# Second convolution's stage of a two-layer metaformer kernel in a new order, with four row buffers, and the first convolution's weights split by quarter

## What was changed

In the second convolution's stage: GpSimd issues the gathers of images 4 to 7 all ahead of the first scatter. The rows to scatter have four buffers instead of two, with two semaphores for their landing, and a scatter waits for the one two images before. The gate multiplies tokens that are not normalised: a matrix product subtracts the mean over channels from the gate's weights once, and VectorE multiplies the logits with the reciprocal deviation. So the tokens are turned straight after the convolution is added. `route` runs one image earlier, at the end of `images`; VectorE places image b-2 while ScalarE takes the root for image b-1; the normalised input of the convolution has two buffers, as have its statistics; ScalarE splits the second mixture's weights ahead of the normalisation of image b+2, and takes that norm's root before it copies the second half of the convolution. Loop indices are plain numbers.

At the start: the convolution's weights are split quarter by quarter as they arrive, the edge rows with their quarter. ScalarE zeroes five tiles that GpSimd zeroed; GpSimd zeroes the others ahead of its iotas. VectorE makes the constants (`constants`) after the norm of tile 3 instead of ahead of the first norm.

```diff
@@ -331,6 +338,7 @@
     PAIRS = [(a, b) for a in range(NS) for b in range(NS) if abs(a - b) <= 1]
     POOL_PAIRS = (1, 4, 7)
 
+    HI_ORDER = [x for a in range(NS) for x in (*(p for p in PAIRS if p[0] == a), a)]
     EDGES = [(0, 0, 1, NG), (KW - 1, NS - 1, 0, NG - 1)]
 
     def quad(q):
@@ -356,6 +364,9 @@
 
     def part(ap):
         return ap.bitcast(F32)
+
+    def hi_count(x):
+        return HI_ORDER.index(x) + 1
 
 
 
@@ -389,6 +400,10 @@
                 tile(4 * j + i, j + i // 4, i % 4)
         for n in range(NT0 - 4, NT0 + 2):
             tile(n, n // 4, n % 4)
+
+    def rows_free(eng, b):
+        if b >= 4:
+            eng.wait_ge(scat[b % 2], 16 * NG * (b // 2 - 1))
 
...
@@ -600,6 +617,12 @@
 
         @block.gpsimd
         def _(pool):
+            for t in (wmH, wmL):
+                nc.gpsimd.memset(part(t[:]), 0.0).then_inc(zeroed, 1)
+            for t in (xH, xL):
+                nc.gpsimd.memset(part(t[:, :, :, 0:1]), 0.0).then_inc(zeroed, 1)
+                nc.gpsimd.memset(part(t[:, :, :, TP - 1:TP]), 0.0).then_inc(zeroed, 1)
+
             numbered = Chain(pool, iotas, 0)
...
@@ -623,21 +646,15 @@
             nc.gpsimd.memset(fill[:, 0:ROW - 1], 0.0).then_inc(fill_ok, 1)
             nc.gpsimd.memset(fill[:, ROW - 1:ROW].bitcast(I32), FAR).then_inc(fill_ok, 1)
 
-            for t in (wmH, wmL, weS, *eS, *eL):
-                nc.gpsimd.memset(part(t[:]), 0.0).then_inc(zeroed, 1)
-            for t in (xH, xL):
-                nc.gpsimd.memset(part(t[:, :, :, 0:1]), 0.0).then_inc(zeroed, 1)
-                nc.gpsimd.memset(part(t[:, :, :, TP - 1:TP]), 0.0).then_inc(zeroed, 1)
-
-            pool.wait_ge(zeroed, 11)
+            pool.wait_ge(zeroed, 6)
             for n, i in enumerate(POOL_PAIRS):
                 a, b = PAIRS[i]
-                pool.wait_ge(cwH_ok, i + 1)
+                pool.wait_ge(cwH_ok, hi_count((a, b)))
                 nc.gpsimd.tensor_tensor(main_w(wmL, a, b), main_raw(a, b), part(main_w(wmH, a, b)),
                                         ALU.subtract).then_inc(pool_cwL, 1)
                 pool.wait_ge(pool_cwL, n + 1)
             for q in range(2, NS):
-                pool.wait_ge(cwH_ok, len(PAIRS) + q + 1)
+                pool.wait_ge(cwH_ok, hi_count(q))
                 nc.gpsimd.tensor_tensor(edge_w(q), edge_raw(q), part(edge_w(q)), ALU.subtract).then_inc(weL_ok, 1)
                 pool.wait_ge(weL_ok, q - 1)
 
@@ -691,7 +708,7 @@
                 if b >= 2:
                     pool.wait_ge(back_in[b % 2], images_back(b - 2))
                 if h:
-                    pool.wait_ge(x2_ok, b - HALF + 1)
+                    pool.wait_ge(x2_ok, 2 * (b - HALF + 1))
                 for k in range(2):
                     for g in range(NG):
...
@@ -700,18 +717,20 @@
                             bounds_check=(h + 1) * TH * N - 1, oob_is_err=False).then_inc(back_in[b % 2], 16)
 
             def rows_away(b):
-                p = b % 2
+                p = b % 4
                 if b == 0:
                     pool.wait_ge(slots_filled, 16 * E)
-                else:
-                    pool.wait_ge(scat, 16 * NG * b)
+                if b >= 2:
+                    pool.wait_ge(scat[b % 2], 16 * NG * (b // 2))
+                pool.wait_ge(xn4_ok[0], b + 1)
+                pool.wait_ge(xn4_ok[1], b + 1)
                 pool.wait_ge(rows_ok, b + 1)
                 pool.wait_ge(slot_ok, b + 2)
                 for g in range(NG):
                     nc.gpsimd.indirect_dma_start(
                         out=slots, out_offset=bass.IndirectOffsetOnAxis(ap=slot[:, p, g:g + 1], axis=0),
                         in_=rows[p][:, g, :], in_offset=None, bounds_check=SLOTS - 1,
-                        oob_is_err=False).then_inc(scat, 16)
+                        oob_is_err=False).then_inc(scat[b % 2], 16)
 
             for h in range(2):
                 pool.wait_ge(scat0[h], 16 * 2 * NG * HALF)
@@ -721,13 +740,9 @@
                 rows_back(b)
             for q in range(2):
                 pool.wait_ge(ys_out[q], 16 * (NT0 // 2))
-            rows_back(4)
-            rows_back(5)
-            rows_away(0)
-            rows_back(6)
-            rows_away(1)
-            rows_back(7)
-            for b in range(2, NB):
+            for b in range(HALF, NB):
+                rows_back(b)
+            for b in range(NB):
                 rows_away(b)
 
...
@@ -774,14 +789,19 @@
                 nc.scalar.activation(xH[:, g, :, 1:TP - 1], xn1[:], ACT.Copy).then_inc(xH_ok, 1)
 
             act.wait_ge(consts_ok, 1)
+            for t in (weS, *eS, *eL):
+                flat = t[:].rearrange("p a b c -> p (a b c)" if t is weS else "p b t -> p (b t)")
+                nc.scalar.activation(flat, nought[0:flat.shape[0], 0:1].to_broadcast(flat.shape), ACT.Copy).then_inc(zeroed_act, 1)
             tiles_hi(0)
 
-            act.wait_ge(zeroed, 3)
-            for a, b in PAIRS:
-                act.wait_ge(raw_in[a], 16)
-                nc.scalar.activation(main_w(wmH, a, b), main_raw(a, b), ACT.Copy).then_inc(cwH_ok, 1)
-            for q in range(NS):
-                nc.scalar.activation(edge_w(q), edge_raw(q), ACT.Copy).then_inc(cwH_ok, 1)
+            act.wait_ge(zeroed, 1)
+            act.wait_ge(zeroed_act, 5)
+            for x in HI_ORDER:
+                if x in PAIRS:
+                    act.wait_ge(raw_in[x[0]], 16)
+                    nc.scalar.activation(main_w(wmH, *x), main_raw(*x), ACT.Copy).then_inc(cwH_ok, 1)
+                else:
+                    nc.scalar.activation(edge_w(x), edge_raw(x), ACT.Copy).then_inc(cwH_ok, 1)
             for g in range(1, 3):
                 tiles_hi(g)
...
@@ -868,15 +888,18 @@
             by_tiles(act, tile)
 
 
+            def std_3(b):
+                std(var3, b + 1, 0, std3, lnb3[b % 2])
+
             def norm3(b):
-                std(var3, b + 1, 0, std3, lnb3)
                 act.wait_ge(shift3, b + 1)
-                if since(b, 1):
-                    act.wait_ge(tr3_ok, 2 * b)
+                if b >= 2:
+                    act.wait_ge(tr3_ok, 2 * (b - 1))
                 for t in range(NG):
-                    i = nc.scalar.activation(xn3[:, t, :], X[:, t, ds(b, 1), :].rearrange("p o c -> p (o c)"), ACT.Identity,
-                                             bias=lnb3[:, 8, t:t + 1], scale=lnb3[:, 7, t:t + 1])
-                i.then_inc(xn3_ok, 1)
+                    i = nc.scalar.activation(xn3[b % 2][:, t, :], X[:, t, b, :], ACT.Identity,
+                                             bias=lnb3[b % 2][:, 8, t:t + 1], scale=lnb3[b % 2][:, 7, t:t + 1])
+                    if t % TPB == TPB - 1:
+                        i.then_inc(xn3_ok, 1)
...
@@ -897,27 +920,24 @@
                     cbuf[:, TPB * h:TPB * (h + 1)].rearrange("p g s h -> p (g s h)"), ps[:, 2 + h, :],
                     ACT.Copy).then_inc(cb_ok, 1)
 
-            def chan4(b, bank=6):
+            def chan4(b):
                 for h in range(2):
                     act.wait_ge(tr4_ok, 2 * b + h + 1)
-                    if since(b, 1):
+                    if b:
                         act.wait_ge(gate1_ok, b)
-                    nc.scalar.activation(xc4[:, TPB * h:TPB * (h + 1), :], ps[:, bank + h, :].rearrange(
+                    nc.scalar.activation(xc4[:, TPB * h:TPB * (h + 1), :], ps[:, 4 + h, :].rearrange(
                         "p (g t) -> p g t", t=P), ACT.Copy).then_inc(xc4_ok, 1)
 
-            def row_copies(b, p):
+            def row_copies(b):
                 act.wait_ge(x3_ok, 2 * b + 2)
-                if since(b, 2):
-                    act.wait_ge(scat, 16 * (NG * (b - 1)))
-                nc.scalar.activation(rows[p][:, :, C:2 * C], X[:, :, ds(b, 1), :].rearrange("p g o c -> p g (o c)"),
-                                     ACT.Copy).then_inc(rows_ok, 1)
-
-            def norm4(b, p):
+                rows_free(act, b)
+                nc.scalar.activation(rows[b % 4][:, :, C:2 * C], X[:, :, b, :], ACT.Copy).then_inc(rows_ok, 1)
+
+            def norm4(b):
                 act.wait_ge(shift4, b + 1)
-                if since(b, 2):
-                    act.wait_ge(scat, 16 * (NG * (b - 1)))
+                rows_free(act, b)
                 for t in range(TPB, NG):
-                    i = nc.scalar.activation(rows[p][:, t, 0:C], X[:, t, ds(b, 1), :].rearrange("p o c -> p (o c)"),
+                    i = nc.scalar.activation(rows[b % 4][:, t, 0:C], X[:, t, b, :],
                                              ACT.Identity, bias=lnb[:, 8, t:t + 1], scale=lnb[:, 7, t:t + 1])
                 i.then_inc(xn4_ok[1], 1)
 
@@ -933,19 +953,21 @@
                     std(var4, b, 1, std4)
                 if has(0):
                     conv_copy(b, 0)
+                if has(-1):
+                    chan4(b - 1)
                 if has(1):
                     image_hi(b + 1, 1 - p)
                 if has(-1):
-                    row_copies(b - 1, 1 - p)
```

(201 more changed lines are left out.)

33 lines of the change are left out of this document (11 added, 22 removed).

## What the kernel has to compute

```python
def reference(x, ...):
    x = x + _L0_conv_ref(_ln_c(x), ...)            # convolution over (batch, row, column), batch norm, PReLU
    t = _to_tokens(x)
    t = t + _L0_ffn_ref(_ln_t(t), ...)             # 8 experts, top 2
    x = _from_tokens(t, x)
    x = x + _L1_conv_ref(_ln_c(x), L1_conv_w)      # 3x3, weights -1/0/+1, NHWC
    t = _to_tokens(x)
    t = t + _L1_ffn_ref(_ln_t(t), ...)             # 8 experts, top 1, with a capacity
    return _from_tokens(t, x)

def _L1_ffn_ref(h, gate_w, gate_b, w1, b1, w2, b2):
    C = max(1, math.ceil(1.25 * T / E))
    x = h.reshape(T, D)
    logits = x @ gate_w + gate_b
    probs = jax.nn.softmax(logits, axis=-1)
    idx = jnp.argmax(probs, axis=-1)
    prb = jnp.take_along_axis(probs, idx[:, None], axis=1)[:, 0]
    one_hot = jax.nn.one_hot(idx, E, dtype=jnp.float32)
    pos = (jnp.cumsum(one_hot, axis=0) * one_hot).sum(-1).astype(jnp.int32) - 1
    kept = pos < C
    buf = jnp.zeros((E, C, D), dtype=h.dtype).at[idx, where(kept, pos, C)].set(x, mode='drop')
    hmid = jax.nn.relu(jnp.einsum('ecd,edf->ecf', buf, w1) + b1[:, None, :])
    ybuf = jnp.einsum('ecf,efd->ecd', hmid, w2) + b2[:, None, :]
    ...

def _ln_c(v, eps=1e-06):
    m = jnp.mean(v, axis=-1, keepdims=True)
    s = jnp.var(v, axis=-1, keepdims=True)
    return (v - m) / jnp.sqrt(s + eps)
```

## Baseline

| | us |
|---|---|
| median of 3 runs | 854.62 (853.29 to 858.36) |
| the profiled execution: time / span | 858.45 / 856.6 |
| first convolution's first matmul starts | 43.81 |
| last row store of the first mixture on the chain: start, length | 445.72, 2.48 |
| first matmul of the second convolution starts | 463.98 |
| all scatters landed, the first load of the second mixture starts | 664.50 |
| busy of the span: TensorE / VectorE / ScalarE / GpSimd | 594.1 / 598.3 / 489.2 / 523.0 (69 / 70 / 57 / 61%) |
| busy from 446 to 664.5, VectorE | 134.4 of 218.5 |
| mean granted TensorE clock, 0.50 is 1.2 GHz and 1.00 is 2.4 GHz | 0.838 over the span; 0.68 to 0.91 in the stretches from 446 to 638 |

### Profiler output for the unedited kernel

One profiled execution on the slowest core, in us unless ns is written; L12 is line 12 of the kernel. 1 busy time (PEld: TensorE's weight loads), 2 busy tenths in 40 slices (PEclk: granted clock), 3 DMA queues, 4 the chain that ended last, 5 costly groups with the idle time before them and its releaser, 6 DMA issues.

```text
span 856.6 us, 12356 instructions
## 1 busy us (share of the span) xinstructions
PE 594.1 (69%) x2805; PEld 461.2 (54%) x2805; DVE 598.3 (70%) x1719; ACT 489.2 (57%) x864; POOL 523.0 (61%) x524
## 2 busy tenths in 40 slices
PE   0079992443447999999984897674851699889970
PEld 0055652443435777787763686563640477667750
DVE  7799616889855777777664777674852288889891
ACT  0833215565517897798974566454540377777750
POOL 7344510377777778167777747776346047777775
PEclk9989995555559999999996978887965699999995
DMA  9926679944439999789963355552661614445410
GB/s 208 199 63 167 175 198 301 321 101 144 140 112 293 324 312 322 236 279 320 333 233 87 123 197 177 172 153 88 223 178 50 155 63 132 135 143 153 126 38 12
DMA packets 122580, 153.88 MB, mean 180 GB/s; under 512 B 16340, under 2 KB 90299, under 8 KB 121376
## 3 DMA queue, kind: packets, MB, share of 16 engines
q1 hardware_dynamic: 108352, 124.85, 49.9%
q0 software_dynamic: 13984, 28.46, 10.4%
q10 hardware_dynamic: 192, 0.02, 0.0%
HBM read 80.42 MB, written 70.42 MB: 176 GB/s over the span
## 4 chain that ended last, share of the span: by engine, by line
PE 37%; DVE 22%; issue 11%; ACT 10%; POOL 9%; DMA 6%; SPq 3%; POOLq 0%; DVEq 0%; ACTq 0%
PE banks L1461 9%; PE banks L1463 7%; PE banks L1462 7%; PE banks L1467 6%; POOL slots_scratch L711 4%; POOL rows_back L697 3%; PE banks L1524 3%; DMA tile_rows<-l_rows_scratch 3%; PE banks L1495 2%; PE banks L1494 2%; DVE ln_stats L1054 2%; DMA slots_scratch<-rows_out,slot 2%; DVE l_hidden_lo L1398 2%; DVE l_z_neg L1414 2%; ACT conv_w_hi L782 2%
## 5 line engine op out<-in xcount | busy, mean ns | idle before, releaser
L671 POOL DMA_INDIRECT l_rows_scratch<-rows,slots x128 | 129.1, 1009 | 76.9 <-issue 76.6
L697 POOL DMA_INDIRECT rows_back<-l_y_scratch,y_rows_of_tokens x128 | 136.3, 1065 | 62.6 <-issue 38.4
L747 POOL DMA_INDIRECT out_x<-l_out,rows_rest x80 | 87.0, 1087 | 26.1 <-issue 26.1
L711 POOL DMA_INDIRECT slots_scratch<-rows_out,slot x64 | 63.8, 997 | 55.4 <-ACT rows_out L912 21.3
L850 ACT ACTIVATE hidden<-banks,tile_w 128x512 f32<-128x512 f32 x92 | 63.3, 689 | 24.0 <-PE banks L1463 15.7
L1231 DVE TENSOR_TENSOR tile_x_lo<-banks,tile_x_hi 128x512 fp32r<-128x512 f32 x46 | 31.8, 692 | 57.1 <-ACT tile_x_hi L841 57.1
L1596 PE MATMUL banks<-image_hi,conv_w_sign 128*128 128x512 f32 x144 | 66.0, 458 | 2.6 <-DVE image_lo L1299 2.6
L1398 DVE TENSOR_TENSOR l_hidden_lo<-l_hidden,l_hidden_hi 128x512 fp32r<-128x512 f32 (+1 forms) x96 | 61.0, 636 | 5.5 <-ACT l_hidden_hi L982 5.4
L1596 PE MATMUL banks<-image_lo,conv_w_sign 128*128 128x512 f32 x144 | 63.9, 443 | 0.0
L1254 DVE TENSOR_TENSOR hidden_lo<-hidden,hidden_hi 128x512 fp32r<-128x512 f32 x92 | 62.5, 720 | 0.9 <-ACT hidden_hi L859 0.9
L1000 ACT ACTIVATE l_hidden<-banks,l_biases 128x512 f32<-128x512 f32 (+1 forms) x96 | 59.7, 622 | 4.9 <-PE banks L1463 4.2
(11 more groups left out here) (263 smaller groups left out, 1905.1 us busy)
## 6 DMA issues: line engine op xcount, KB each, us to landing
tile_w<-l_weights_scratch SPq DMA_DIRECT2D x46, 518.0 KB, 5.3
tile_rows<-l_rows_scratch SPq DMA_DIRECT2D x46, 272.0 KB, 6.0
l_y_scratch<-y_rows SPq DMA_DIRECT2D x46, 256.0 KB, 5.2
slots_scratch<-empty_row SPq DMA_DIRECT2D x8, 1290.0 KB, 15.0
l_weights_scratch<-l_w_split SPq DMA_DIRECT2D x16, 512.0 KB, 4.1
l_w_parts<-l_weights_scratch SPq DMA_DIRECT2D x8, 1024.0 KB, 5.7
rows_norm<-slots_scratch SPq DMA_DIRECT2D x8, 640.0 KB, 4.6
conv_w_raw<-in_L_conv_weight SPq DMA_DIRECT2D x4, 1152.0 KB, 16.8
```

The costliest lines, as they stand in the source:

```text
L671: nc.gpsimd.indirect_dma_start(out=xs, out_offset=bass.IndirectOffsetOnAxis(ap=pos[:, k, b, g:g + 1], axis=0), in_=rowb[:, b, g, :], in_of ...
L697: nc.gpsimd.indirect_dma_start(out=back[:, b % HALF, k, g, :], out_offset=None, in_=ys[0:(h + 1) * TH * N, :], in_offset=bass.IndirectOffs ...
L711: nc.gpsimd.indirect_dma_start(out=slots, out_offset=bass.IndirectOffsetOnAxis(ap=slot[:, p, g:g + 1], axis=0), in_=rows[p][:, g, :], in_o ...
L747: nc.gpsimd.indirect_dma_start(out=out_rows, out_offset=bass.IndirectOffsetOnAxis(ap=rB[q][:, k0 + t, C + 1:C + 2].bitcast(U32), axis=0), ...
```

## Timing with the edit

The kernel now needs 4.7% less time.

| | before | changed |
|---|---|---|
| median, us | 854.91 | 818.66 |
| ratio of the changed kernel to the one before | | 0.953 (0.9495 to 0.9565) |
| span of the profiled execution, us | 856.6 | 818.1 |
| first product of the first convolution | 43.81 | 36.77 |
| first gather of expert outputs (GpSimd) | 368.83 | 362.08 |

The gain by the ratio is 4.7%, not the 3.1% that was forecast: the changed kernel would take 814.5 us where the one before takes 854.62, just under the forecast range. The medians are over four executions each and give 0.958; without the changed kernel's one slow execution (835.0 us) the means of those listed give 0.956, at the upper end of the ratio's interval, so the gain is known to about half a per cent. All of it lies ahead of the second mixture.

The account below looks back on a forecast made before the run. The prediction took the VectorE and ScalarE chain, about 20 us an image, to bound the second convolution's stage once gathers and landings no longer held it: 854.6 - 18 - 4 - 6 + 1, about 828 us, range 815 to 844.

Parts of the forecast that it names:

- The start, forecast 6 us less 1: At the kernel's start: norm about 8 us earlier, 6 us taken as gain; the moved constants may give back 1 us.
- The pace of a round: Second convolution's stage: 20 us an image holds from image 2's low part; image 7's near 590, not 608, gaining 18 us.
- Four buffers take the wait for a landing out: Second convolution's stage: with four row buffers no wait for a scatter's landing remains; counted within the 18 us gain.
- The gathers run through, so that image 7's come early: GpSimd's queue: gathers run from about 458 to near 542 instead of ending near 575; part of the 18 us gain.
- The scatters follow from 542 at 10 us an image and don't bound it: GpSimd's queue after the gathers: scatters start at 542, take 10 us an image and do not set the stage's end.
- Behind the last image, 4 us: After the last image: the gate skips waiting for the norm and row copies for a landing, giving 4 us.
- The side on which it could end slower: Second convolution's stage: each convolution waits for VectorE's whole round, 27 us an image over six images, 868 us; slower, chance 0.02.

## Looking back

### Why the prediction was right in direction and too small

The main cause of the gain: GpSimd's queue of indirect transfers lost its pauses. In the kernel before it stood idle for 55 us ahead of the scatters of the second convolution's stage, 17 of them mere issue time; in the changed kernel for 19.5 us, 18 of them issue time. From its first gather at 362 us to its last scatter at 623 it hardly waits for anything, and the stage ends with it. Two parts of the change did that, about equally. GpSimd's own part (all gathers ahead of the scatters, four row buffers, and a scatter that waits for the one two images before), with the rest of the stage and the start as before, shortened the stretch from the first low part (VectorE's rest of image 0's float32r split, `image_lo`) to the last scatter by 17.6 us (199.6 to 182.0; whole kernel 0.981 of before). The new order within an image, with two buffers and the old order of gathers and scatters, shortened it by 15.8 us (to 183.8; 0.970 with the new start). Both together did so by 29.3 us (170.3). The new start alone was worth 0.9% of the kernel. The kernel as a whole took 0.953 (0.9495 to 0.9565) of before.

In the profiled executions the second mixture's first load came 38.8 us earlier, where the forecast had 27: up to the first low part 9.5 us instead of 5, from there to that of image 7 28.8 us instead of 18, and behind it 0.5 us instead of 4.

Point by point:

- **The start, forecast 6 us less 1.** Right in kind. The norm came 13.5 us earlier, not 8, and ScalarE's split then ran without a wait for the last quarter of the weights. The first product came 7.0 us earlier and GpSimd's first gather 6.75 us earlier, and with the new start alone the kernel took 0.991 (0.987 to 0.995) of before. No loss by the late constants shows in that. Image 0's low part was 9.5 us earlier. This figure varies by some us from one profiled execution to the next: with the same new start the low part came at 457.2 us where nothing else was changed, at 453.8 with the new order within an image but the old queue and two buffers, and at 457.5 with the changed kernel's gathers and scatters in their old order.
- **The pace of a round: one image takes 19 to 20 us when nothing else holds it, and 20 us then holds.** This is the step that failed, as a term of the sum. A round is the time between the same instruction of two neighbouring images. The two rows it used are not the same point of a round: the first is VectorE's low part of one image, the second ScalarE's leading part of the next, 2.5 us ahead of the low part. From low part to low part the free round was 21.4 us before. And the change makes it 17.95: VectorE no longer waits 3.8 us in each free round for ScalarE to split the second mixture's weights, and multiplies the logits for 0.25 us more. The trace of before had the term in plain sight (27.2 us of idle time of VectorE in the stage, ahead of its own half of the split); the prediction never put the earlier weight split into its sum. From the first low part to that of image 7 it took off 18 us and 28.8 were measured (146.7 to 117.9), 4.0 of them ahead of image 2, where the forecast took off none. These 10.8 us are most of the miss.
- **Four buffers take the wait for a landing out.** More than half right. Of 12.5 us of waiting for landings 5.1 stayed, since no scatter goes ahead of the last gather, at 540 us, and image 4 wants the buffer of image 0 at 547.
- **The gathers run through, so that image 7's come early.** They did, and ended at 540 as forecast (542), but this gave nothing. With the old order of gathers and scatters put back, the kernel took 0.956 (0.951 to 0.960) of before against 0.953: counted from image 0's, image 7's low part came 9 us later, and counted from the first gather the last scatter was issued after 261.6 us against 261.2. The queue was full in either order, and so it ended at the same time.
- **The scatters follow from 542 at 10 us an image and don't bound it.** Wrong, though it cost the sum little, as the pace forecast was too slow to meet this bound. Behind the last gather the 64 scatters went back to back, the first at 540.4 us and the last at 623.3. The slots of image 7 were ready at 603.7 us and its scatters began at 614. With the changed kernel's 32 gathers of the second expert's output for images 4 to 7 left out (42 us of queue) the kernel got another 1% faster, to 0.943, so the queue held the end by 8 us. Behind that lies the next bound, the rounds: GpSimd then waited 38.9 us for slots, and only the last three images' slots came closer together than their scatters, at 10.3 us an image, can go.
- **Behind the last image, 4 us.** No gain, though its reason holds: image 7's slots were ready 40.6 us behind its low part before and 32.8 us after. But to the first load of the second mixture it took 55.3 us before and 54.8 us after, as the queue wasn't free sooner.
- **The side on which it could end slower** (ScalarE's root of image b+2 ahead of the convolution's second copy ties each image to VectorE's round) showed only with the split in its old place. (27 us over six images, against the pace of 20, would have made about 870 us and not 868.) With the split of the second mixture's weights put back behind the norm the round was 24.0 us and the kernel took 0.989 of before: 31 us, three quarters of the gain, hang on where two copies of 0.6 us stand. In ScalarE's timeline of that run the split waits for VectorE's statistics, then for TensorE and then for the norm; with the old order around it the same late split gave rounds of 21.4 us. That the root's new place makes the difference is read from this timeline; no run moves the root alone.

The Trainium skill, page "Perfetto Trace Analysis", section "DMA Instruction — SWDGE (GPSIMD)", says that the end of such an instruction in a profile is the end of descriptor generation, not of the movement. This trace agrees: a scatter occupies GpSimd for 0.98 us, and the last one has landed 2.35 us after its start. It is GpSimd's side of the transfers, 64.7 us busy and 18.0 us of issue time for 64 scatters, that ended the stage, and not the movement of the rows.

### What to carry to other kernels

Measure a pipeline's round between the same instruction of two neighbouring rounds, in a stretch that nothing holds, and then list the waits inside the round: one that the change removes may come off every round, as 3.8 us did here. A queue that serves two flows (gathers in, scatters out) ended at its own length once it was full, in either order, so ask what leaves it idle, too few buffers or rows that come too late; here both cures were needed for the whole gain. Work that only feeds a later stage, such as this weight split, belongs where its engine is idle, if a partner engine waits for it within the round.

### What the runs showed of the hardware that was not expected

VectorE's small constants were slow only beside work of GpSimd. Before, the cast of 128x384 ran beside GpSimd's memsets; in the changed kernel the same cast runs later, while GpSimd stands idle (54.2 to 58.1 us). The first row is of before, the second of the changed kernel, timelines of VectorE:

```profile
5.81 3.21 DVE L1035 CAST float_cols<-int_cols 128x384 f32<-128x384 int32 x1 [4.48 <-POOL int_tiles L606]
```

```profile
57.36 0.35 DVE L1063 CAST float_cols<-int_cols 128x384 f32<-128x384 int32 x1
```

It took 3.21 us against 0.35. From this cast to the last of the constants it took 10.7 us (5.81 to 16.5) before and 5.2 us (57.36 to 62.6) after, and 2.21 of these were one small comparison that started at 58.19 beside a subtraction of GpSimd, from 58.11 to 60.32. The Trainium skill, page "SBUF — State Buffer", section "Who interferes with whom", says that VectorE in its two-port mode and GpSimd take one pair of ports as an exclusive lock, so that the later one waits for the whole instruction of the other. This trace agrees with that, though it does not show in which mode the cast ran: ahead of the change the cast ended at 9.02 us, within 0.3 us of the end of the memset that GpSimd ran from 6.14 to 8.80, and the next one, from 8.93 to 11.64, lasted as long as GpSimd's next memset, from 8.74 to 11.61.
